# Second attention stage: the maximum is subtracted by TensorE, and GpSimd adds the segment marks between the gathers of two chunks

**Trace summary.** The page is one execution under the profiler, slowest core; times in us unless marked ns, Lnnn a source line. Parts: engine busy times, 40 slices in busy tenths (PEclk is TensorE's granted clock), DMA queues, the critical chain, the costliest instruction groups (busy, mean ns, idle before and its releaser), DMA issues. The chain is left out here.

```text
span 5916.7 us, 83895 instructions
## 1 busy us (share of the span) xinstructions
PE 3943.7 (67%) x14719; PEld 2056.7 (35%) x14719; DVE 4612.5 (78%) x8721; ACT 3229.6 (55%) x5657; POOL 4185.1 (71%) x4849
## 2 busy tenths in 40 slices
PE   2322566555488888788878777775999677777710
PEld 1221222222134443566534333332444344444400
DVE  6887999999699999677656666666999666766679
ACT  1222555555466666899967777775676333333300
POOL 7777777777765653778577777776887677777720
PEclk7555555555599999899977888887999788888855
DMA  5774333333366665799834444443444223232288
GB/s 125 179 192 117 86 87 88 85 85 85 80 181 182 182 182 162 207 250 247 216 106 122 123 123 123 123 121 79 95 94 93 59 69 71 70 69 69 69 336 373
DMA packets 940930, 799.43 MB, mean 135 GB/s; under 512 B 664703, under 2 KB 731212, under 8 KB 936835
## 3 DMA queue, kind: packets, MB, share of 16 engines
q1 hardware_dynamic: 808157, 639.80, 37.6%
q0 software_dynamic: 125504, 131.83, 10.7%
q10 hardware_dynamic: 7174, 26.80, 1.1%
HBM read 485.27 MB, written 323.72 MB: 137 GB/s over the span
## 5 line engine op out<-in xcount | busy, mean ns | idle before, releaser
L226 ACT ACT_TABLE_LOAD x511 | 655.6, 1283 | 70.8 <-PEq L2077 21.2
L1065 POOL DMA_INDIRECT m<-l2s_out,l2s_snum x392 | 391.9, 1000 | 145.1 <-issue 107.4
L1029 POOL DMA_INDIRECT l_rows<-eo,l_num x392 | 413.4, 1055 | 108.6 <-issue 106.5
L1065 POOL DMA_INDIRECT xg<-l3b_out,l3b_snum x392 | 396.2, 1011 | 110.4 <-issue 87.9
L1065 POOL DMA_INDIRECT x<-l_out,l_snum x392 | 391.9, 1000 | 107.0 <-issue 91.8
L1029 POOL DMA_INDIRECT l3b_rows<-g_rows,l3b_num x392 | 388.9, 992 | 106.2 <-issue 92.3
L1029 POOL DMA_INDIRECT l3a_rows<-m,l3a_num x392 | 388.4, 991 | 106.3 <-issue 89.3
L1029 POOL DMA_INDIRECT l_rows<-in_x,l_num x392 | 387.9, 990 | 106.6 <-issue 92.5
L1029 POOL DMA_INDIRECT l2s_rows<-vc_rows,l2s_num x392 | 385.5, 983 | 106.2 <-issue 99.1
L1029 POOL DMA_INDIRECT l_rows<-x,l_num x392 | 379.1, 967 | 113.1 <-issue 94.8
L1281 POOL DMA_INDIRECT pre_src_rows<-in_x,all_idx_src x362 | 370.6, 1024 | 120.1 <-issue 120.1
(11 more groups left out here) (425 smaller groups left out, 12944.4 us busy)
## 6 DMA issues: line engine op xcount, KB each, us to landing
l_far<-far_d SPq DMA_DIRECT2D x196, 256.0 KB, 4.1
xh<-l_both SPq DMA_DIRECT2D x98, 512.0 KB, 3.1
l_both<-xh SPq DMA_DIRECT2D x98, 512.0 KB
xg<-l2s_bg_row SPq DMA_DIRECT2D x97, 512.0 KB
dl_xin<-xg SPq DMA_DIRECT2D x31, 1600.0 KB, 20.6
l2s_bg_x<-x SPq DMA_DIRECT2D x97, 260.0 KB, 2.9
x<-ts_row SPq DMA_DIRECT2D x31, 812.5 KB
l_keep<-keep_d SPq DMA_DIRECT2D x196, 128.0 KB, 4.0
```

The source lines that it names most:

```text
L226: act.add_instruction(mybir.InstLoadActFuncSet(name=nc.get_next_instruction_name(), ins=[], outs=[], act_func_set_id=which))
L1029: pool.indirect_dma_start(self.buf[k.q][:, j, at:at + w], None, table, bass.IndirectOffsetOnAxis(ap=self.num[k.q][:, m, j:j + 1], axis=0)) ...
L1065: pool.indirect_dma_start(self.table, bass.IndirectOffsetOnAxis(ap=self.num[k.q][:, j:j + 1], axis=0), self.out[k.q][:, j, 0:self.cols], N ...
```

**Starting point.**

| what | value |
|---|---|
| median of 3 runs | 5902.46 us |
| profiled execution, span | 5918.42 us, 5916.7 us |
| VectorE, whole span | 4612.5 us, 78% |
| TensorE, whole span | 3943.7 us, 67% |
| GpSimd, whole span | 4185.1 us, 71% |
| start of two successive climb scans (L916) | 1999.11 and 2006.67 us |
| VectorE scans L1689, L948, L916, mean | 1281, 1284, 1282 ns |
| VectorE L1727 weights, L963 reciprocal, L968 quotient, L828 scale_to | 694, 227, 418, 684 ns |
| ScalarE exponential L934, mean | 630 ns |
| TensorE four transposes L1763, in the timeline | 0.60 us |

**Computes.**

```python
def _L1_gnn_ref(x, edge_index, edge_attr, W_l, b_l, W_r, b_r, W_e, att, bias, gamma, beta):
    xl = (x @ W_l + b_l).reshape(n, HEADS, C)
    xr = (x @ W_r + b_r).reshape(n, HEADS, C)
    e = (edge_attr @ W_e).reshape(-1, HEADS, C)
    g = jax.nn.leaky_relu(xl[src] + xr[dst] + e, NEG_SLOPE)
    logits = jnp.einsum('ehc,hc->eh', g, att)
    amax = jax.ops.segment_max(logits, dst, num_segments=n)
    ex = jnp.exp(logits - amax[dst])
    denom = jax.ops.segment_sum(ex, dst, num_segments=n)
    alpha = ex / (denom[dst] + 1e-16)
    msg = xl[src] * alpha[..., None]
    out = jax.ops.segment_sum(msg, dst, num_segments=n).reshape(n, HEADS * C) + bias
```

**Change tried.** VectorE's subtraction of the maximum from the score goes to TensorE, as a matmul with the negative identity that accumulates into the score's bank; the exponential then reads that bank. VectorE's addition of previous maximum and segment mark goes to GpSimd, which does it behind the gather of its slot. In the programs of VectorE and TensorE some work is reordered.

```diff
+    c.minus = sc.sb("minus", [P, P])
...
+                step(dve.tensor_scalar(c.minus[:], c.ident[:], -1.0, None, ALU.mult))
...
             @block.gpsimd
             def _(pool):
...
-                gather_scatter(pool, c, rows, None, 0)
+
+                def body(k0, _1, _2, _3, k4):
+                    if k0:
+                        rows.gather(pool, k0, following(c, k0))
+                    if k4:
+                        hold(pool, m["climbed"], k4.n)
+                        hold(pool, sm.summed, k4.n - 1) if not k4.start else None
+                        hold(pool, m["carried_on"], k4.n - 1) if not k4.start else None
+                        pool.tensor_tensor(sm.ex[:, 0, :], sm.top[k4.u][:, 0:CE], sm.far[k4.u][:], ALU.add).then_inc(m["carried"], 1)
+                slots(pool, c.NCH, 4, body)
...
             @block.scalar
...
                     if k4:
-                        sm.exp_near(act, k4.n)
+                        act.wait_ge(m["lowered"], k4.n)
+                        act.activation(sm.ex[:, 1, :], p_score[:], ACT.Exp).then_inc(sm.near_exped, 1)
...
             @block.vector
...
-                    if k4:
-                        dve.wait_ge(m["climbed"], k4.n)
-                        sm.shift_near(dve, k4, p_score[:])
-                        if not k4.start:
-                            dve.wait_ge(m["carried_on"], k4.n - 1)
-                        carried = step(sm.carry_far(dve, k4))
                     if k6:
...
                         sm.quotient(dve, kept.out[k6.q][:, :, 0:D]).then_inc(kept.out_ready, 1)
-                    if k4:
-                        step.ended(carried)
-                        sm.shift_far(dve, k4)
                     if k2:
...
                         norm.scale_to(dve, k2, hT[k2.q])
+                    if k4:
+                        dve.wait_ge(m["carried"], k4.n)
+                        sm.shift_far(dve, k4)
...
             @block.tensor
...
                         ins.then_inc(m["x_turned"], 1)
+                    if k4:
+                        hold(pe, m["climbed"], k4.n)
+                        pe.matmul(p_score[:], c.minus[:], sm.top[k4.u][:, 1:CE + 1], start=False, stop=True, skip_group_check=True
+                                  ).then_inc(m["lowered"], 1)
                     if k7:
                         hold(pe, kept.out_ready, k7.n)
                         stat.add(pe, kept.out[k7.q], m["sums_added"])
-                    if k3:
-                        if k4:
-                            hold(pe, sm.shifted, k4.n)
-                        hold(pe, m["g_ready"], k3.n)
-                        pe.matmul(p_score[:], c.w_att1[:], g[:], start=True, stop=True).then_inc(m["scored"], 1)
                     if k5:
                         if k6:
                             hold(pe, kept.out_ready, k6.n)
                         sm.turn(pe, c, k5)
+                    if k3:
+                        if k4:
+                            hold(pe, sm.near_exped, k4.n)
+                        hold(pe, m["g_ready"], k3.n)
+                        pe.matmul(p_score[:], c.w_att1[:], g[:], start=True, stop=True).then_inc(m["scored"], 1)
```

More of the change, by code:

```diff
@@ L1587, in conv_gatv2 @@
         end_gathered = s.swdge_sem("end_gathered")
-        m = s.sems("climbed carried_on bottomed x_turned src_out keep_used g_summed g_ready scored early_step even_step odd_step "
+        m = s.sems("climbed lowered carried carried_on bottomed x_turned src_out keep_used g_summed g_ready scored early_step even_step odd_step "
                    "sums_added valued end_ready end_turned end_put")
```

**Outcome.** The kernel now needs 1.8% more time.

The kernel after the change takes 6014.45 us (median of 4 runs, 6006.91 to 6017.87), against 5903.39 us for the kernel before (4 runs, 5901.33 to 5905.34). The ratio is 1.018, 95% interval 1.0169 to 1.0192: slower by 111 us. The forecast was 5930 us, between 5884 and 5985.

The account below looks back on a forecast made before the run. VectorE bounded the kernel before (148.1 of 150 us busy); afterwards a two-slot loop through GpSimd, about 15.7 us or 7.85 a slot against 7.56, adds 0.29 x 98 = 28 us: 5930 us, 8 in 10 between 5884 and 5985.

Parts of the forecast that it names:

- The bound of VectorE lifts: In this stage, VectorE loses two 128x512 operations of 0.69 us each per chunk and needs only about 6.1 us.
- TensorE as the next floor, 7.35 us a chunk: TensorE's work per chunk, about 6.4 us plus some 0.95 of the new subtraction, allows a gain of at most 0.2 us.
- The loop through GpSimd as what binds: The gather of chunk t comes after the addition for t-5, which waits for the climb: 7.85 us a slot against 7.56.
- The size of the loop, 15.7 us: Sum over two slots of addition, index copy, gathers, landing, transposes, subtraction, exponential and VectorE's work: plus 28 us in all.
- The price of the addition, half its time per chunk: In the two-slot loop, an addition on GpSimd slower than the estimated 1.3 us would cost half its excess per chunk.
- The worry over VectorE's port use: GpSimd's addition, estimated at about 1.3 us, might be held up by VectorE's port use, costing half its excess per chunk.

Follow-up runs that it names:

- TensorE's half alone: Changed kernel, but GpSimd's program is that of before and VectorE does the addition ahead of the quotient: 5894.65 us (9 runs), ratio 0.9976 to the kernel before.

**Why the prediction was wrong.**

**The bound of VectorE lifts: right, and worth little.** VectorE was busy 148.1 of 150 us in the stage and lost two operations of 0.69 us per chunk; afterwards it was busy 112.2 of 150. Per chunk that is 7.46 us before and 6.4 after, where 6.1 had been forecast; that leaves it well below TensorE's 7.45.

**TensorE as the next floor, 7.35 us a chunk: nearly right, 0.1 us low.** In two variants that do not wait for gathered rows (the gather one chunk further ahead; GpSimd's program left as it was), TensorE is busy 298 of 300 us at 7.46 and 7.45 us a chunk, against 7.55 before the change. The subtraction by matmul takes a busy 1.02 us. So the change, in this order of TensorE's program, could bring no more than 0.1 us a chunk. With TensorE's half alone the kernel took 5894.65 us against 5909.74 for the kernel before in the same series of runs, ratio 0.9976 (0.9965 to 0.9987).

**The loop through GpSimd as what binds: right, and this is the main cause.** Before, GpSimd gathered up to three chunks ahead of the others: in the running stage a chunk's last gather ended some 19.4 us before its transposes. The new program puts the gather of chunk n+4 ahead of the addition for chunk n, and the addition waits for chunk n's climb scan (VectorE's running maximum). So a gather cannot start before a climb scan has ended that stands two slots ahead of the one that needs its rows. The climb, the addition, four gathers, their landing, the transposes, the subtraction that stands behind the transposes in TensorE's program, the exponential, the weights and the scans up to the next climb form a loop over two slots. It measured 17.16 us, 8.58 a slot; chunks went from 7.554 to 8.573 us, 98.9 us over the stage. Moving the gather one chunk further ahead, with the addition left on GpSimd, gave 5903.85 us, ratio 0.9993 (0.9983 to 1.0002): the whole loss gone. Moving it one chunk nearer put the loop into one slot: 6893.95 us.

**The size of the loop, 15.7 us: the step that failed.** The forecast had about 28 us of loss from it (7.85 us a chunk), and 111 came. Term by term: addition 1.3 (measured 1.27, and 0.28 before it), index copy 0.2 to 0.7 (0.29), gathers 5.0 (5.36), landing 1.75 (2.89), transposes 0.6 (0.49), subtraction 1.0 (1.14), exponential 0.65 (0.63), VectorE 4.8 (4.82). The landing, that is the time from the last gather's end to the transposes, 1.14 us too short, and the gathers, 0.36 too short, are the miss: the loop is 1.46 us longer than forecast, 1.46/2 x 98 = 72 us of the 84 between 5930 and 6014. The other 12 us lie outside the stage, within what executions of one kernel differ by (5898.55 to 5921.12 us for the kernel before). I had read the landing at the very start of the stage, before the stage's stores had begun. The changed kernel shows the same quantity in the running stage. From the view of its gathers, 1900 to 2200 us (68 of the 140 have a landing in it), from the issue, where the one that I read had 1604.98 - 1602.29 = 2.69 us:

```profile
DMA to landing us min/median/max: 2.7/4.2/5.4
```

The value I took is the smallest of this stretch. The kernel before ran far enough ahead to hide it, so its trace had no wait to read it from. When 448 of the 512 KB of the slot's largest store were left out, the landing fell from 2.89 to 2.56 us and the chunk from 8.573 to 8.262 (one run), so traffic is part of it and not all; the rest of the landing is open. The gathers' term came from the kernel before, where a gather took 0.955 us in the mean. In the 48 turns of the new loop it took 1.10 us, because some of the four now start while VectorE is in an operation with both inputs in SBUF (below).

**The price of the addition, half its time per chunk: wrong as a way to reckon.** With the addition given back to VectorE and GpSimd's wait kept, the kernel took 6007.57 us, not the 5942 that 1.27 us less in the loop would give. The way from climb to first gather got only 0.42 us shorter, as the first gather now followed the index copy by 0.57 us instead of 0.16 (why is not shown), and the landing got 0.81 us longer. With the slot's largest store cut to an eighth in both kernels, the two landings were 2.56 and 2.86 us, 0.30 apart. So a step taken from a loop moves the other steps in time, and here the rows came, for the larger part of the difference, into the slot's other transfers.

**The worry over VectorE's port use: wrong for the addition, right for the gathers.** The forecast feared that VectorE would hold up the addition on GpSimd. It did not: the 98 additions took 1.26 to 1.29 us. The gathers were held up. A gather took 0.94 us by itself; in the changed kernel, between 1700 and 2350 us, 82 of 302 took more than 1.01 us, up to 1.83, and all 82 started while VectorE was in its running sum or its last subtraction, both with two SBUF inputs. In the turns of the loop this adds 4 x (1.10 - 0.94) = 0.64 us, or about 31 us of the 111 by an estimate that leaves the other steps as they are. It costs that only because the loop binds: with the gather one chunk further ahead 144 of 329 gathers were held up, and the kernel lost nothing. The index copy shows the same before the change, where it took 0.72 us, and 0.18 after: in all 80 turns between 1700 and 2350 us it ended 0.02 us ahead of the end of VectorE's running sum, a scan of two SBUF tiles (in one, the copy ran from 2005.69 to 2006.47 us and the scan until 2006.49). The Trainium skill, "SBUF — State Buffer", "Who interferes with whom", says that a VectorE instruction with two SBUF inputs contends with a GpSimd instruction that reads SBUF, and that issue order decides which of the two blocks; the trace agrees, the copy, issued second, lasting to the scan's end. The Trainium skill, "GPSIMD Engine Reference", "Engine selection", puts an elementwise operation with two inputs at about twice VectorE's time on GpSimd; the trace agrees, 1.27 us against 0.68.

**What to carry to other kernels.**

An engine that prefetches may look half idle and still be the wrong place for work that waits on a late result: the wait ends its look-ahead, in program order, and every latency that it hid comes onto a loop. Before such a move, lay out the loop through both engines, divide it by the slots that it spans, and give the prefetch one more slot than it seems to need; here that one constant was worth 111 us (6014.45 against 5903.85). Look also at which instructions of its neighbour each gather will run beside: one with both inputs in SBUF held it up. Read a transfer's latency from the busiest stretch of the stage, by its median and not by its first transfer, and do not subtract a removed step from a loop that contains a transfer without asking which other transfers it will then meet.

**What the runs showed of the hardware.**

- The time of one indirect gather on GpSimd, in the mean 955 ns in the kernel before, was 1084 ns after the change, 1173 ns with one more chunk of look-ahead and 1156 ns with TensorE's part alone, over the same stretch of the stage, and 972 ns with one chunk less. In all eight kernels a gather took 0.94 to 1.00 us unless it started while VectorE was in a 128x512 operation with both inputs in SBUF; then it took up to 1.94 us. The kernels differ in how many of their gathers took more than 1.01 us: in this order 3 of 325, 82 of 302, 144 of 329, 142 of 324 and 22 of 356. Thinning the slot's largest store did not shorten the gathers.
- From the start of the index copy to the first gather GpSimd took 0.34 us where the copy followed the addition, and 0.78 us in two kernels where it followed a wait. The cause is open.
- From the issue of a gather to its rows' landing, 128 rows of 260 bytes, the changed kernel shows 2.7 to 5.4 us, median 4.2, between 1900 and 2200 us.
- The subtraction on TensorE, a float32 matmul of 128x128 by 128x512 with the negative identity, took 1.02 us at a granted clock of 1.00, the 2.4 GHz level, against 0.69 us for the subtraction on VectorE. With one chunk less of look-ahead TensorE waited 8.8 us in each slot, the granted clock of the stretch was 0.75, and each of the two matmuls of the subtraction took 1.06 us instead of 0.59.
